# A graph network on one core: Relu on ScalarE, a third fetched tile in layers two and three

**Trace summary.** One profiled execution on the slowest core, in us unless ns is written; L12 is line 12 of the kernel. 1 busy time (PEld: TensorE's weight loads), 2 busy tenths in 40 slices (PEclk: granted clock), 3 DMA queues, 4 the chain that ended last, 5 costly groups with the idle time before them and its releaser, 6 DMA issues.

```text
span 3114.1 us, 71506 instructions
## 1 busy us (share of the span) xinstructions
PE 2752.4 (88%) x18947; PEld 2208.5 (71%) x18947; DVE 2939.9 (94%) x5277; ACT 2096.1 (67%) x4537; POOL 2254.4 (72%) x2360
## 2 busy tenths in 40 slices
PE   5888878778699999999989999999998999999998
PEld 3666666666477777777767777777776777777776
DVE  5899999999799999999989999999997999999998
ACT  4888888888366666666656666666665666666665
POOL 4777777777277777777757777777776777777774
PEclk7999999999899999999989999999998999999999
DMA  7544444444222222322223222232222222222221
GB/s 173 130 136 132 135 133 133 132 134 134 66 69 70 66 72 66 71 67 66 72 50 72 66 71 67 66 72 66 68 58 68 67 66 72 66 67 71 66 68 43
DMA packets 263064, 262.28 MB, mean 84 GB/s; under 512 B 60728, under 2 KB 185192, under 8 KB 262772
## 3 DMA queue, kind: packets, MB, share of 16 engines
q1 hardware_dynamic: 186980, 205.94, 21.7%
q0 software_dynamic: 75488, 54.16, 10.7%
q10 hardware_dynamic: 560, 1.81, 0.2%
HBM read 219.51 MB, written 42.15 MB: 84 GB/s over the span
## 4 chain that ended last, share of the span: by engine, by line
POOL 33%; DVE 26%; issue 25%; PE 4%; DVEq 3%; ACT 2%; DMA 1%; SPq 0%; ACTq 0%
POOL xg L317 19%; POOL yg L317 14%; DVE prod L448 10%; DVE msg L483 6%; DVE spread L518 6%; PE acc L946 3%; ACT parts L735 1%; DVE x_masked L537 1%; DVE q L508 1%; DVE rest L489 1%; PE cnt L893 1%; DMA xg<-node_table,idx_src 1%; ACT onehot L807 0%; PE w_ps L880 0%; DVEq L442 0%
## 5 line engine op out<-in xcount | busy, mean ns | idle before, releaser
L317 POOL DMA_INDIRECT xg<-node_table,idx_src x1764 | 1670.6, 947 | 609.1 <-issue 506.2
L946 PE MATMUL acc<-onehot,spread 128*128 128x392 bf16 x9408 | 1657.5, 333 | 103.0 <-DVE spread L518 101.7
L807 ACT ACTIVATE onehot<-iota,neg_hi 128x392 uint8<-128x392 f16 x2352 | 1239.4, 612 | 643.5 <-PE acc L946 643.5
L946 PEld LDWEIGHTS acc<-onehot,spread 128*128 128x128 bf16 x9408 | 1340.6, 147 | 357.7 <-DVE spread L518 114.1
L483 DVE TENSOR_REDUCE msg<-prod 128x128 f32<-128x2048 f32 (+1 forms) x392 | 788.1, 2010 | 0.1
L448 DVE SCALAR_TENSOR_TENSOR prod<-w_ps,xg 128x512 f32<-128x512 f32 x1176 | 730.6, 681 | 10.1 <-DMA xg<-node_table,idx_src 9.5
L518 DVE TENSOR_TENSOR spread<-q,parts 128x1024 bf16<-128x1024 bf16 x1176 | 737.1, 682 | 0.2 <-ACT parts L730 0.2
L317 POOL DMA_INDIRECT yg<-y_table,idx_dst x588 | 576.4, 980 | 208.1 <-issue 177.2
L880 PE MATMUL w_ps<-wpart,ea 112*128 112x256 bf16 x2352 | 364.6, 279 | 147.5 <-DVE prod L448 130.8
L893 PE MATMUL cnt<-cols_now,tab_parts 98*128 98x256 bf16 x3528 | 442.1, 276 | 3.0 <-ACT xg L813 2.4
L880 PEld LDWEIGHTS w_ps<-wpart,ea 112*128 112x128 bf16 x2352 | 193.1, 99 | 293.3 <-DVE prod L448 263.6
(11 more groups left out here) (123 smaller groups left out, 1130.8 us busy)
## 6 DMA issues: line engine op xcount, KB each, us to landing
cols_now<-one_hot_columns SPq DMA_DIRECT2D x294, 196.0 KB
ea<-edge_parts SPq DMA_DIRECT2D x294, 192.0 KB
xg<-node_table,idx_src POOLq DMA_INDIRECT x1764
lo_all<-lo_rows SPq DMA_DIRECT2D x394, 64.0 KB
one_hot_columns<-cols_new SPq DMA_DIRECT2D x50, 392.0 KB
hi_all<-hi_rows SPq DMA_DIRECT2D x50, 196.0 KB
yg<-y_table,idx_dst POOLq DMA_INDIRECT x588
edge_parts<-yh SPq DMA_DIRECT2D x147, 64.0 KB
```

Of the source, the lines that this page charges most:

```text
L317: pool.indirect_dma_start(out=to[:, b, t * width:(t + 1) * width], out_offset=None, in_=rows, in_offset=bass.IndirectOffsetOnAxis(ap=idx[w ...
L807: ins = nc.scalar.activation(high_byte[:, b, t], iota[:], ACT.Abs_reciprocal_sqrt, scale=STEP, bias=neg_hi[:, bass.ds(local * G + t, 1)])
L946: last = nc.tensor.matmul(acc[:, 0:HI], columns_of[:, :, t], onehot[:, b, t, :], start=False, stop=end and n == 2 and t == G - 1)
```

**Old kernel.**

| what | value |
|---|---|
| time, median of 3 (lowest to highest) | 3117.56 us (3113.56 to 3118.94) |
| profiled execution: its time, and its span | 3116.33 us, 3114.1 us |
| VectorE busy | 2939.9 us, 94% |
| TensorE busy in matmuls | 2752.4 us, 88% |
| GpSimd busy | 2254.4 us, 72% |
| ScalarE busy | 2096.1 us, 67% |
| chain that ended last, by engine | GpSimd 33%, VectorE 26%, issue 25%, TensorE 4%, VectorE's sequencer 3%, ScalarE 2% |

**Task.**

```python
def _nnconv(x, src, dst, edge_attr, Wn, bn, Wr, b, n_nodes):
    w = jax.nn.relu(edge_attr @ Wn + bn).reshape(E, f_in, f_out)   # 16 x 16 per edge
    msg = jnp.einsum('ei,eio->eo', x[src], w)
    sums = jax.ops.segment_sum(msg, dst, num_segments=n_nodes)
    cnt = jax.ops.segment_sum(jnp.ones((E,)), dst, num_segments=n_nodes)
    return sums / jnp.maximum(cnt, 1.0)[:, None] + x @ Wr + b
```

**Modification.**

- `products`: the Relu leaves VectorE. ScalarE applies it to the edge weights in PSUM, in place, one instruction per half group (`rectify`), and VectorE multiplies with one instruction per half group in place of two.
- In layers two and three every second group gathers five tiles and fetches three; layer one and the first pass stay at six and two. The stored columns and rows hold three tiles for every second group in all passes.
- In the layers the mask is placed in PSUM by ScalarE behind `matches`, and not by VectorE behind the sum.
- ScalarE's order in a group is now: Relu, `copy_x`, the two copies of the message, `matches`, mask. `matches` waits for half of the scatter of two groups before, and then for all of it; `scatter` goes tile by tile in the layers, all three parts of a tile together.

```diff
-FETCH_FROM = (6, 6)
+FETCH_FROM = (6, 5)
+FROM = ((6, 6), (6, 6), (6, 5), (6, 5))
...
-                for k in range(2):
-                    t = h * HALF + k * 2
-                    ins = nc.vector.scalar_tensor_tensor(
-                        out=prod[:, b, :].rearrange("p (o x) -> p o x", o=F)[:, :, t * F:(t + 2) * F],
-                        in0=w_ps[h][:, k * 512:(k + 1) * 512].rearrange("p (o x) -> p o x", o=F), scalar=0.0,
-                        in1=xg[:, b, t * F:(t + 2) * F].unsqueeze(1).broadcast_to([P, F, 2 * F]),
-                        op0=ALU.max, op1=ALU.mult)
-                ins.then_inc(S["prod_done"], 1)
+                dve.wait_ge(S["relu_done"], upto(g - GROUPS, 2, h + 1))
+                nc.vector.tensor_tensor(
+                    prod[:, b, :].rearrange("p (o h k x) -> p h k o x", o=F, h=2, k=2)[:, h],
+                    w_ps[h][:].rearrange("p (k o x) -> p k o x", k=2, o=F),
+                    xg[:, b, h * HALF * F:(h + 1) * HALF * F].rearrange("p (k x) -> p k x", k=2)
+                    .unsqueeze(2).broadcast_to([P, 2, F, 2 * F]), ALU.mult).then_inc(S["prod_done"], 1)
...
                 reduce_group(g, b, S["hi_part"], F)
-                place_mask(g, local, b, 1)
                 split_message(g, b, msg, S["red_done"], upto(g, 1, 1))
...
+            def rectify(g):
+                for h in range(2):
+                    act.wait_ge(S["w_done"], upto(g - GROUPS, 2, h + 1))
+                    nc.scalar.activation(w_ps[h][:], w_ps[h][:], ACT.Relu).then_inc(S["relu_done"], 1)
+
+            def place_mask(g, local, b):
+                act.wait_ge(S["s_ready"], upto(g, 3, 0))
+                nc.scalar.activation(mask_words[:, b * LO * G // 2:(b + 1) * LO * G // 2],
+                                     masks[:, bass.ds(local * (2 * LO * G) + LO * G, LO * G)].bitcast(i32), ACT.Copy
+                                     ).then_inc(S["mask_placed"], 1)
...
                 if behind:
+                    rectify(g)
+                    copy_x(g, b, k)
                     copy_high(g - 1, 1 - b, msg, S["red_done"], upto(g, 1, 0))
                     copy_mid(g - 1, 1 - b)
                 matches(g, local, b)
+                place_mask(g, local, b)
...
-                if ahead:
-                    copy_x(g + 1, 1 - b)
...
             def matches(g, local, b):
                 act.wait_ge(S["oh_act"], upto(g, 1, 0))
-                act.wait_ge(S["scat_done"], upto(g, 1, 0) - 1)
                 for t in range(G):
+                    if t == 0:
+                        act.wait_ge(S["half_done"], upto(g - GROUPS, 1, 0) - 1)
+                    if t == HALF:
+                        act.wait_ge(S["scat_done"], upto(g, 1, 0) - 1)
```

More of the change, by code:

```diff
@@ L47, in upto, with gathers_done, slots @@
     return (g + 2) * n + k
-def gathers_done(u, b, h):
-    tiles = HALF if h == 0 else FETCH_FROM[b] - HALF
-    return u * (16 * tiles) + 16 * tiles
+def gathers_done(u, b, h, k):
+    tiles = [HALF if h == 0 else FROM[j][b] - HALF for j in range(k + 1)]
+    before = sum(16 * ROUNDS * t for t in tiles[:k])
+    return u * (16 * tiles[k]) + (before - k * ROUNDS * 16 * tiles[k] + 16 * tiles[k])
+def slots(k, b):
+    end = SLOT[b] + N_FETCH[b]
+    return end - (G - FROM[k][b]), end
 def gnn_kernel(nc, x_t, src_i, dst_i, ea0, ea1, bd_y_d, w_rep, w_sel, bd_msg, bd_upd,
@@ L187, in gnn_kernel @@
             rstd_ready ln_ready rows_ln rows_tr x2_ready h_ready h_tr tab_ready rc_chain root_mm cnt_mm
-            scaled x_n_in last_in w_y_in w_y_ready hi_src_ready hi_dst_ready masks_made mask_placed ea0_copied x_mm x_mask_done y_row_mm out_done
+            scaled relu_done half_done x_n_in last_in w_y_in w_y_ready hi_src_ready hi_dst_ready masks_made mask_placed ea0_copied x_mm x_mask_done y_row_mm out_done
             hi_ready hi_out hi_in lo_ready cols_made cols_out fetch_mm src_masked x_selected x_copied select_made
@@ L311, in _, with gather_group @@
         def _(pool):
-            def gather_group(rows, to, width, which, g, local):
+            def gather_group(rows, to, width, which, g, local, k):
                 b = local % 2
@@ L315, in gather_group @@
                     pool.wait_ge(S["prod_done"], upto(g, 2, h + 1) - 4)
-                    for t in range(h * HALF, min((h + 1) * HALF, FETCH_FROM[b])):
+                    for t in range(h * HALF, min((h + 1) * HALF, FROM[k][b])):
                         pool.indirect_dma_start(
@@ L328, in _ @@
             for local in range(GROUPS):
-                gather_group(y_table, yg, ROW_Y, "dst", local, local)
+                gather_group(y_table, yg, ROW_Y, "dst", local, local, 0)
             pool.wait_ge(S["pass_done"], 1)
@@ L334, in _ @@
                 for local in range(GROUPS):
-                    gather_group(table, xg, F, "src", l * GROUPS + (GROUPS + local), local)
+                    gather_group(table, xg, F, "src", l * GROUPS + (GROUPS + local), local, l + 1)
         @block.vector
@@ L406, in mask_x @@
                 dve.wait_ge(S["y_row_mm"], upto(g, 1, 0) - 1)
-                s0, s1 = SLOT[b], SLOT[b] + N_FETCH[b]
+                s0, s1 = slots(0, b)
                 nc.vector.scalar_tensor_tensor(
                     out=x_masked[:, s0:s1, :], in0=lo_all[:, s0:s1, :], scalar=lane_of[:, 4:5],
-                    in1=w_ps[0][:, b * 512:b * 512 + N_FETCH[b] * P].rearrange("p (t e) -> p t e", e=P), op0=ALU.is_equal, op1=ALU.mult).then_inc(S["x_mask_done"], 1)
+                    in1=w_ps[0][:, b * 512:b * 512 + (s1 - s0) * P].rearrange("p (t e) -> p t e", e=P), op0=ALU.is_equal, op1=ALU.mult).then_inc(S["x_mask_done"], 1)
             def split_hi(k, tmp, step, at_match):
@@ L438, in _, with products @@
             first_view = [prod[:, b, 0:G * ROW_Y].rearrange("p (o t j) -> p o t j", o=F, t=G) for b in range(2)]
-            def products(g, u, b, h):
-                dve.wait_ge(gathered[b][h], gathers_done(u, b, h))
+            def products(g, u, b, h, k):
+                dve.wait_ge(gathered[b][h], gathers_done(u, b, h, k))
                 if h == 1:
                     dve.wait_ge(S["x_copied"], g - (GROUPS - 1))
-                dve.wait_ge(S["w_done"], upto(g - GROUPS, 2, h + 1))
-                for k in range(2):
-                    t = h * HALF + k * 2
-                    ins = nc.vector.scalar_tensor_tensor(
-                        out=prod[:, b, :].rearrange("p (o x) -> p o x", o=F)[:, :, t * F:(t + 2) * F],
-                        in0=w_ps[h][:, k * 512:(k + 1) * 512].rearrange("p (o x) -> p o x", o=F), scalar=0.0,
-                        in1=xg[:, b, t * F:(t + 2) * F].unsqueeze(1).broadcast_to([P, F, 2 * F]),
-                        op0=ALU.max, op1=ALU.mult)
-                ins.then_inc(S["prod_done"], 1)
+                dve.wait_ge(S["relu_done"], upto(g - GROUPS, 2, h + 1))
[4 more added lines that the diff above has]
+                    .unsqueeze(2).broadcast_to([P, 2, F, 2 * F]), ALU.mult).then_inc(S["prod_done"], 1)
             def first_products(g, u, b):
@@ L469, in first_products @@
                 for h in range(2):
-                    dve.wait_ge(gathered[b][h], gathers_done(u, b, h))
-                    end = min((h + 1) * HALF, FETCH_FROM[b])
+                    dve.wait_ge(gathered[b][h], gathers_done(u, b, h, 0))
+                    end = min((h + 1) * HALF, FROM[0][b])
                     ins = multiply(yg[:, b, h * HALF * ROW_Y:end * ROW_Y], ea0_ps[b][:], h * HALF, end)
@@ L474, in first_products @@
                         dve.wait_ge(S["y_row_mm"], upto(g, 1, 1))
-                        ins = multiply(w_ps[1][:, b * 512:b * 512 + N_FETCH[b] * ROW_Y], now, end, G)
+                        ins = multiply(w_ps[1][:, b * 512:b * 512 + (G - end) * ROW_Y], now, end, G)
                     ins.then_inc(S["prod_done"], 1)
-                place_mask(g, g, b, 0)
+                place_mask(g, b)
             def reduce_group(g, b, free, inner):
@@ L504, in one_hots, with place_mask @@
                 ins.then_inc(S["oh_dve"], 1)
-            def place_mask(g, local, b, k):
-                dve.wait_ge(S["masks_made"], GROUPS if k else g + 1)
-                nc.vector.tensor_scalar(mask_words[:, b * LO * G // 2:(b + 1) * LO * G // 2], mask_of(k, local).bitcast(i32), 0, None,
+            def place_mask(g, b):
+                dve.wait_ge(S["masks_made"], g + 1)
+                nc.vector.tensor_scalar(mask_words[:, b * LO * G // 2:(b + 1) * LO * G // 2],
+                                        masks[:, bass.ds(g * (2 * LO * G), LO * G)].bitcast(i32), 0, None,
                                         ALU.bitwise_or).then_inc(S["mask_placed"], 1)
@@ L522, in spread_part @@
                     ALU.mult).then_inc(S["s_ready"], 1)
-            def mask_of(k, local):
-                return masks[:, bass.ds(local * (2 * LO * G) + k * LO * G, LO * G)]
             def spread_group(g, b):
@@ L529, in spread_group, with mask_src @@
                     spread_part(g, b, n)
```

(91 more changed lines are left out.)

**Effect.** Slower: a run takes 0.53% more time than it did.

The changed kernel took 3132.65 us (median of 5, 3131.32 to 3135.54), the kernel before 3113.7 us beside it: ratio 1.0053, 95% interval 1.0043 to 1.0064. The medians lie 19 us apart, and the ratio stands for about 17 us. It is slower by half a per cent, clear of the noise.

The account below looks back on a forecast made before the run. GpSimd's gathers (7.50 us a group) and VectorE (7.42) were taken to bound layers two and three together. 3117.6 - 29 (those layers) + 10 (first pass) gave about 3098 us, range 3055 to 3140.

Parts of the forecast that it names:

- forecast +10 us: First pass: wider columns add 20 us on VectorE, of which 10 us are left after hiding under the wait for gathers.
- the right 20 us for VectorE's wider instructions: First pass: columns grow from 1024 to 1280 elements, a tenth of a microsecond on each of 200 instructions, 20 us.
- about half of it should hide: First pass: about half of the added cost hides under VectorE's wait for gathers, leaving 10 us.
- The longer wait for the columns' source: First pass: the wait of 26.1 us for the columns' source may grow; no size given.
- forecast -29 us: Layers two and three: each group takes 0.15 us less over 196 groups, 29 us.
- the gathers cease to bind: Layers two and three: GpSimd falls from 7.50 us a group to 6.9, with 5.5 gathers on average.
- ScalarE and TensorE would fit below VectorE: Layers two and three, per group: ScalarE 7.05 us, TensorE 7.3 us, VectorE about 7.2, waits keeping the group at 7.35.
- VectorE's relief: Layers two and three: merged products and moved mask save 0.47 us a group by the rows, 0.25 counted, to about 7.2.
- 7.35 had been forecast: Layers two and three: four engines at 6.9 to 7.3 us, their waits on one another keeping the group at about 7.35.
- forecast unchanged: Layer one: still gathers six tiles a group and stays at 7.5 us.
- The rival: Layers two and three: ScalarE's Relu ahead of copies delays VectorE, group 7.5 us or above, total 3140 us; slower: chance 0.25.
- its side remark: First pass, within the rival for 3140 us: it loses its 20 us.

**Why the prediction was wrong.**

The kernel took 3132.65 us against 3113.7 before; 3098 us had been forecast. Two terms of the sum were mis-sized. The first pass was to lose 10 us and lost 27.8; layers two and three were to gain 29 us and gained 9.7. Either miss alone would have left the time about as it was; together they made it longer.

**The first pass, forecast +10 us, measured +27.8 us. This is the main cause of the longer time.** The third stored tile widens the making of the one-hot columns, which all four passes pay for in the first one. With the stored columns put back to two tiles the node table of the first pass was ready at 841.6 us as before (841.1) and the kernel took 3117.46 us, ratio 1.000. With three tiles stored and never used it was ready at 868.1 us and the kernel took 3139.49 us. The size varies somewhat: 868.9 us in the changed kernel's profile, 863.3 us in a later kernel with the same first pass.

The forecast had the right 20 us for VectorE's wider instructions (measured 18.8 on 200 of them) and the right place to hide them, VectorE's wait for gathers of 41.6 us. What failed is the step "about half of it should hide", which left 10 us: it was taken of those 20 us alone. The longer wait for the columns' source had been named as possible, but had no term in the sum, and a longer wait for TensorE had not been thought of. The larger load and what follows from it made VectorE wait 10.8 us more for its source, TensorE's scatters held it for 18.5 us more, and two smaller items (waits for ScalarE, longer one-hot rows) added 10.6. With the 18.5 us of columns in the stretch counted this is 58.4 us, of which the 31.1 us that VectorE gave up waiting for gathers hid about half. That the share of one half came out is luck: no row stood behind it, and it fell on a sum three times as large.

Before, the pass was held by the gathers: VectorE waited for them in each of the 49 rounds. After, it waited for them in three, and the pass was held by VectorE with what it waits for in turn, the source rows, TensorE and ScalarE. Taking away either half of the cost brought the kernel's time back to the one before: with VectorE making the columns of four tiles in place of five it took 3114.66 us (first table at 847.0 us), with the source rows of only four tiles loaded 3119.56 us (852.9 us); both keep the gain of layers two and three. The two together cost 27 us of first pass, more than the sum of each (5.4 and 11.3 us). The likeliest reason is the gathers' slack, under which a cost hides until the slack is used up; no run changed the slack itself.

TensorE's granted clock in the first pass (100 to 780 us) fell from 0.98 to 0.91 of 2.4 GHz, while TensorE waited longer for the columns (62.0 us before, 97.4 after). At each moment the trace has the clock at 1.2 or at 2.4 GHz, and 0.91 is a mean over both. The Trainium skill, page "TensorE: Matmul & The Clock Gate", section "What's actually happening", names two states of this clock, 1.2 and 2.4 GHz. The trace agrees with that. With matmuls of zeros put into TensorE's wait the clock was 1.00, the first table was ready at 863.3 us and the kernel took 3127.19 us. In a kernel run beside it, with the same first pass but without the zeros, the clock was 0.93 and the first table came at 863.3 us too. So the clock is not what made the first pass long; what it costs by itself no run separates from the cost of the zeros.

**Layers two and three, forecast -29 us, measured -9.7 us.** That the gathers cease to bind held: GpSimd was busy for 490 of 700 us instead of 529, and in layer two it waited 70.1 us for VectorE, for which it had not waited before. That ScalarE and TensorE would fit below VectorE held too: per group of 7.40 us they were busy for 6.70 and 7.11 us, 7.05 and 7.3 had been forecast. The step that failed is VectorE's relief, taken as 0.25 us a group: from start to start it is 0.065 us. VectorE's busy time did fall as forecast, from 7.42 to 7.17 us a group, but busy time is not its pace. The mask that left VectorE, 0.18 us by its duration, saved nothing, since it ran between the sum and the operation that waits for the sum, and the time from one to the other is 2.31 us with it and without it. Two products for four saved 0.13 us and not the 0.29 that the durations give (4 x 681 against 2 x 1218 ns), because neighbours overlap. The wider x mask takes back 0.13 us in every second group.

Over 196 groups 0.065 us is 12.7 us. From the first to the last sum of each of the two layers the saving is 14.6 us together (1458.2 to 1443.6), a mean step of 7.44 us where 7.35 had been forecast. The stretches around them, where the layers begin and end, grew by 4.9 us (49.0 to 53.9), which had no term in the forecast, and 9.7 us are left. At the end of layer two, for instance, VectorE waits 6.0 us for TensorE's last scatter, 3.2 before. With two tiles fetched everywhere these stretches take 54.2 us as well, so they come with the moved Relu and mask or with the new orders, and not with the third tile; with which of these is not shown.

That VectorE is what binds was shown by cutting about 0.46 us of its work from each group (from the first spread's start to the first product 1.80 us became 1.34): the kernel took 3071.42 us and the group 7.10 us, with TensorE busy without a gap.

By the Trainium skill, page "VectorE: DVE Perf Modes", section "The TRN2 errata — SBUF-src ops pay a fixed extra latency per instruction", a float32 addition of two tensors of N elements takes (N+151)/0.96 ns, measured as 691 ns at 512. An estimate by this formula for 1024 elements is 1224 ns, and merging four operations of 512 elements into two of 1024 would save 0.31 us. The trace's durations, of products that read PSUM, are near these (681 and 1218 ns), but from start to start the merging saved 0.13 us.

**Layer one, forecast unchanged, took 1.3 us less.** It still gathers six tiles, and layer one of the other changed kernels takes 753.9 to 754.9 us. The rival, that ScalarE with the Relu ahead of its copies would delay VectorE, did not come about: in layer two VectorE's list of waits has none for ScalarE. The total that this rival gave, 3140 us, is near the measured one, but only its side remark, that the first pass loses 20 us, is what happened.

**What to carry to other kernels.**

A cost that one stage pays once for all later stages must be summed with everything that it lengthens, transfers and waits too, and set against the slack of that stage: here 58 us met 31 us of slack. Before a relief of a saturated engine is counted, take it from start to start in the timeline, and look at what the instruction stands between: one that fills the gap between a result and its reader is free where it is. And before the second binding engine of a stage is relieved, ask what the first can then give: half a gather less in a group, 0.62 us of GpSimd, was worth 0.04 us (8.3 us over 196 groups); 0.46 us off VectorE was worth 0.31 us (61.1 us).

**What the runs showed that had not been expected.**

Eight matmuls of zeros in every second group of the first pass, put into TensorE's wait for the columns, raised its granted clock there from 0.91 to 1.00. VectorE's wait for TensorE at the one-hot rows, 21.2 us in the changed kernel, was gone, but its wait for the source rows was 47.4 us instead of 35.9: one wait largely took the place of the other.

The one-hot rows on VectorE, untouched by the change, took 369 ns behind the wide columns and 344 ns before. With wide columns and the clock at 1.00 it was still 367 ns, with wide columns and the small load 366, with narrow columns and the large load 341. So it goes with the wide instructions and not with the clock or the load; why is open.
